# Attention probabilities spread over the partitions: keys four apart, two half-size batches of transfers per quarter

### What is the reference?

```python
# layer 0, per image; x2 is [512, 1024]
xn = group_norm(x2)                                    # 32 groups
qkv = einsum('oc,bct->bot', qkv_w, xn) + qkv_b
weight = softmax(einsum('bct,bcs->bts', q * scale, k * scale))
a = einsum('bts,bcs->bct', weight, v)                  # attend
out = (x2 + proj_w @ a + proj_b) / sqrt(2)
# layer 1: the same attention without the norm, then out + x
```

### What was edited?

The transpose takes the keys of a block four apart (key 4i + t of each 128) instead of 32 side by side. So block t's row i belongs on partition 4i + t, and one transfer takes 32 source partitions, four rows of 2 KB from each, to all 128 partitions. The buffers get the step of the quarter (b, two of them) as an outer dimension, and each half of a quarter is sent when its two units are transposed: four transfers of 256 KB for each half, eight for a quarter.

```diff
-        blocks = [sb(f"probs_blocks{i}", [P, 4, NB // 4, 2, 2, QUAD]) for i in range(3)]
-        pt = [sb(f"probs_t{i}", [P, 4, NC8, 2, 2 * QUAD]) for i in range(2)]
+        blocks = [sb(f"probs_blocks{i}", [P, 4, 2, NB // 4, 2, QUAD]) for i in range(3)]
+        pt = [sb(f"probs_t{i}", [P, 4, 2, NC8, 2, QUAD]) for i in range(2)]
...
-            return 16 * 16 * len([n for n in range(g + 1) if n % QUARTERS < SHUFFLED and n % 2 == g % 2])
+            return 8 * 16 * len([n for n in range(g + 1) if n % QUARTERS < SHUFFLED and n % 2 == g % 2])
...
-            return pt[u // 4 % 2][:, :, 4 * half:4 * half + 4, h, b * QUAD:(b + 1) * QUAD].rearrange("p a c i -> p c a i")
+            return pt[u // 4 % 2][:, :, b, 4 * half:4 * half + 4, h, :].rearrange("p a c i -> p c a i")
...
-                sp.wait_ge(blocks_ready, 1).then_inc(blocks_ready, -1)
-                if g > 1:
-
-                    sp.wait_ge(pt_used, max(g - 1, g // QUARTERS * QUARTERS))
-                for a in range(4):
-                    for to in range(4):
-                        sp.dma_start(pt[g % 2][to * QUAD:(to + 1) * QUAD, a].rearrange("p c h i -> p (c h i)"),
-                                     blocks[g % 3][a * QUAD:(a + 1) * QUAD, to].rearrange("p c h b i -> p (c h b i)")).then_inc(landed[g % 2], 16)
+                for b in range(2):
+                    sp.wait_ge(blocks_ready, 1).then_inc(blocks_ready, -1)
+                    if g > 1 and b == 0:
+
+                        sp.wait_ge(pt_used, max(g - 1, g // QUARTERS * QUARTERS))
+                    for a in range(4):
+
+                        sp.dma_start(pt[g % 2][:, a, b].rearrange("p c h i -> p (c h i)"),
+                                     blocks[g % 3][a * QUAD:(a + 1) * QUAD, :, b].rearrange("p t c h i -> p t (c h i)")).then_inc(landed[g % 2], 16)
...
-                        last = nc.tensor.matmul(out[h * D:(h + 1) * D, 0:256], vst[:, p, c, h * D:(h + 1) * D], pt[quarter % 2][:, :, c, h, :].rearrange("p a (b i) -> p b a i", b=2),
+                        last = nc.tensor.matmul(out[h * D:(h + 1) * D, 0:256], vst[:, p, c, h * D:(h + 1) * D], pt[quarter % 2][:, :, :, c, h, :].rearrange("p a b i -> p b a i"),
...
-                done = nc.vector.transpose(blocks[g % 3][:, :, :, u % 2, u // 2 % 2, :].rearrange("p t c i -> p c t i"), probs_of(layer, u).rearrange("p (c t i) -> p c t i", t=4, i=QUAD))
-                if u % 4 == 3:
+                done = nc.vector.transpose(blocks[g % 3][:, :, u // 2 % 2, :, u % 2, :].rearrange("p t c i -> p c t i"), probs_of(layer, u).rearrange("p (c i t) -> p c t i", t=4, i=QUAD))
+                if u % 2 == 1:
                     done.then_inc(blocks_ready, 1)
```

More of the change, by code:

```diff
@@ L209, in build @@
         FIRST_W = [("k", 0), ("q", 0), ("v", 0), ("v", 1)]
-        raw = blocks[0][:].rearrange("p t c h b i -> p (t c h b i)").rearrange("p (c t) -> p c t", c=KC)
+        raw = blocks[0][:].rearrange("p t b c h i -> p (t b c h i)").rearrange("p (c t) -> p c t", c=KC)
         def hi_count(layer, half, c):
@@ L220, in first_w @@
         def first_w(n):
-            return pt[0][:].rearrange("p a c h i -> p (a c h i)")[:, n * BANK:(n + 1) * BANK].rearrange("p (k m) -> p k m", k=KC)
+            return pt[0][:].rearrange("p a b c h i -> p (a b c h i)")[:, n * BANK:(n + 1) * BANK].rearrange("p (k m) -> p k m", k=KC)
         def w_tile(kind, pair, part):
@@ L272, in probs_of @@
             g = layer * QUARTERS + u // 4
-            return blocks[g % 3][:].rearrange("p t c h b i -> p (t c h b i)")[:, u % 4 * T:(u % 4 + 1) * T]
+            return blocks[g % 3][:].rearrange("p t b c h i -> p (t b c h i)")[:, u % 4 * T:(u % 4 + 1) * T]
         def turned_slot(layer, u):
```

### What does the profiler show before the change?

One profiled execution on the slowest core, in us unless ns is written; L12 is line 12 of the kernel. 1 busy time (PEld: TensorE's weight loads), 2 busy tenths in 40 slices (PEclk: granted clock), 3 DMA queues, 4 the chain that ended last, 5 costly groups with the idle time before them and its releaser, 6 DMA issues. The chain is left out here.

```text
span 454.9 us, 9119 instructions; the slowest of 8 cores (450.4 to 454.9 us)
## 1 busy us (share of the span) xinstructions
PE 421.0 (93%) x3012; PEld 316.6 (70%) x3012; DVE 361.3 (79%) x491; ACT 271.5 (60%) x463; POOL 247.0 (54%) x232
## 2 busy tenths in 40 slices
PE   0399999999999999799999999999999999999895
PEld 0279777776767667576877877777676776767683
DVE  3776878899997889978664597799999779999442
ACT  1566676566557667536544677666656666565354
POOL 1005677566546768745236467665664566765401
PEclk9999999999999999989999999999999999999899
DMA  8400499988897998998500059999888887789843
GB/s 208 117 2 0 117 222 222 216 204 196 208 205 177 233 205 210 217 195 199 133 0 1 12 138 223 212 218 217 203 200 194 198 203 176 179 186 204 190 133 122
DMA packets 30718, 76.13 MB, mean 167 GB/s; under 512 B 8656, under 2 KB 9680, under 8 KB 30672
## 3 DMA queue, kind: packets, MB, share of 16 engines
q1 hardware_dynamic: 26928, 68.73, 64.7%
q10 hardware_dynamic: 3744, 6.82, 6.2%
HBM read 10.51 MB, written 2.10 MB: 28 GB/s over the span
## 5 line engine op out<-in xcount | busy, mean ns | idle before, releaser
L838 POOL TENSOR_SCALAR probs<-probs,row_inv 128x1024 f32<-128x1024 f32 x120 | 135.3, 1129 | 126.0 <-POOLq L837 55.1
L638 DVE TENSOR_REDUCE neg_max<-ps_scores 128x1 f32<-128x1024 f32 x128 | 153.5, 1201 | 46.3 <-DVEq L637 46.2
L500 ACT ACTIVATE probs<-ps_scores,neg_max 128x1024 f32<-128x1024 f32 x120 | 134.3, 1119 | 70.8 <-ACTq L496 70.5
L654 DVE STREAM_TRANSPOSE probs_blocks<-probs 128x1024 f32<-128x1024 f32 x120 | 147.3, 1228 | 3.7 <-POOL probs L838 3.7
L414 PE MATMUL ps_small<-probs_t,v_pixels 128*64 128x256 f32 x1024 | 120.4, 390 | 5.7 <-issue 4.9
L383 PE MATMUL ps_scores<-k_heads,q_heads 64*128 64x512 f32 x768 | 106.2, 408 | 2.5 <-ACT probs L500 1.1
L414 PEld LDWEIGHTS ps_small<-probs_t,v_pixels 128*64 128x64 f32 x1024 | 75.3, 140 | 47.4 <-issue 16.7
L383 PEld LDWEIGHTS ps_scores<-k_heads,q_heads 64*128 64x128 f32 x768 | 67.6, 184 | 32.8 <-issue 11.9
L351 PE MATMUL ps_small<-xs,w_k 128*128 128x512 f32 x192 | 49.0, 406 | 4.2 <-DVE xs L738 3.8
L365 PEld LDWEIGHTS ps_small<-w_v,xs 128*128 128x128 f32 x384 | 46.8, 191 | 4.3 <-issue 4.3
L365 PE MATMUL ps_small<-w_v,xs 128*128 128x256 f32 x384 | 49.4, 286 | 0.0
(11 more groups left out here) (79 smaller groups left out, 358.2 us busy)
## 6 DMA issues: line engine op xcount, KB each, us to landing
probs_t<-probs_blocks SPq DMA_DIRECT2D x480, 128.0 KB, 2.9
w_stage<-w ACTq DMA_DIRECT2D x26, 256.0 KB, 4.5
acc<-x SPq DMA_DIRECT2D x8, 256.0 KB, 6.3
probs_t<-w SPq DMA_DIRECT2D x4, 256.0 KB, 10.2
y<-acc SPq DMA_DIRECT2D x4, 256.0 KB, 2.9
y<-acc SPq DMA_DIRECT2D x8, 128.0 KB, 1.9
w_stage<-w SPq DMA_DIRECT2D x2, 256.0 KB, 10.2
per_partition<-pm SPq DMA_DIRECT2D x1, 20.0 KB, 7.2
```

Source lines behind the costliest of these rows:

```text
L500: nc.scalar.activation(probs_of(layer, u), ps_s[n % SLOTS][:], ACT.Exp, bias=neg_max[:, u % 2:u % 2 + 1], accum_out=row_sum[:, u % 2:u % 2 ...
L638: nc.vector.tensor_reduce(neg_max[:, u % 2:u % 2 + 1], ps_s[(2 * layer * STEPS + u) % SLOTS][:], AX_X, ALU.max, negate=True).then_inc(max_ ...
L654: done = nc.vector.transpose(blocks[g % 3][:, :, :, u % 2, u // 2 % 2, :].rearrange("p t c i -> p c t i"), probs_of(layer, u).rearrange("p ...
L838: nc.gpsimd.tensor_scalar(probs_of(layer, u), probs_of(layer, u), row_inv[:, u % 8:u % 8 + 1], 1.0, ALU.mult, ALU.mult).then_inc(probs_rea ...
```

### What were the times without the change?

| | |
|---|---|
| time, median of 3 runs | 458.48 us (457.02 to 475.25) |
| the profiled execution: time | 456.61 us |
| the profiled execution: span of the slowest core | 454.9 us |
| PE busy | 421.0 us (93%) |
| DVE busy | 361.3 us (79%) |
| ACT busy | 271.5 us (60%) |
| POOL busy | 247.0 us (54%) |
| DMA moved | 76.13 MB, mean 167 GB/s |

### Did it help?

The kernel now needs 12.1% more time.

The changed kernel took 513.03 us (median of 4 runs, 512.83 to 513.20). Against the kernel before it is slower by 12.1%: the ratio is 1.1207 with a 95% interval of 1.1176 to 1.1239. Two of the four runs of the kernel before (475.25 and 472.22 us) were 3% and more above the other two, and like a run of 535.08 us further down they are left out of the ratios. The profiled execution took 513.13 us, with a span of 511.4 us on its slowest core, against 454.9 us before: 56.5 us more.

What follows compares the result with a forecast made beforehand. The prediction took TensorE to bound the kernel where the change acts, with transfers close behind. Early halves were to return about 2 us: 458.5 - 2 = 456.5 us, with nothing added for the spaced read; range 447 to 488 us.

Steps and rivals of the forecast that it cites:

- The step that failed: VectorE's transpose, 1228 ns, 120 times, reads 4-byte elements 16 bytes apart; the forecast sum adds no time for it.
- The sum of the prediction: Whole kernel: 458.5 us less about 2 us from early halves gives 456.5 us.
- its strongest way to the other side: On VectorE, the spaced read runs at half rate, transposes take up to 2.4 us, kernel about 550 us; a good third.
- its own price for the full penalty: VectorE: 361 + 147 = 508 us of work, plus some 45 us idle, makes about 550 us.
- The price of that branch: Half-rate read on VectorE: 147 us more work, about 550 us in all; half that penalty about 480 us.
- some 45 us: VectorE's idle time at the start, at the seam of the layers and at the end, added to its 508 us.
- TensorE as the bound before, the transfers close behind it: Where the change acts: TensorE busy 46.87 of 50 us between 150 and 200 us, DMA engines busy 0.95.
- late landings: TensorE's gaps ahead of matmuls reading the spread probabilities, 3.1 + 3.1 us in two stretches, come from transfers landing late.
- About 2 us from earlier halves and fewer issues: In the spread, 480 issues become 240 and first halves leave about a step earlier, returning about 2 us.
- a step earlier: In the spread, each first half of a quarter's transfers leaves about a step earlier.
- half as many issues take half the time: Spread's issues per quarter: sixteen of 592 ns are 9.5 us; eight are fewer.
- Rows of 2 KB move at the same rate: Spread transfers: 4 KB packets cost about 0.28 us of one engine, 2 KB about 0.14 us, so the rate should stay.

Runs made afterwards that it cites:

- a run of 535.08 us further down: Slowest of four runs of the kernel before with only the transpose's read changed to elements 16 bytes apart; median 513.22 us, ratio 1.1207.

### Why the prediction missed

The prediction was 456.5 us, range 447 to 488 us; measured were 513.03 us, slower by 12.1%. The main cause is the transpose's read: the change makes VectorE fetch its 4-byte elements 16 bytes apart, and one transpose of 128 x 1024 goes from 1228 to 2077 ns, 120 times. With that index order alone put into the kernel before, it took 513.22 us; with the packed order put back into the changed kernel, it took 455.05 us.

**The step that failed** is the one on that read. The sum of the prediction, 458.5 - 2 us, puts the cost of the spaced read at nothing. The prediction named that cost as its strongest way to the other side, but took full speed as the likeliest case and gave no reason for it, only the words that no row shows such a read. The runs show 849 ns more for each transpose in its place. A missing row is no evidence for full speed. It also gave slower by over 2% a chance of only 0.36, and a range that ended at 488 us, below both its own price for the full penalty (550 us) and the time measured.

The Trainium skill has a rule that bears on it, in "Advanced Engine Details and Errata", section "SBUF Cachelines": SBUF's lines are of 16 bytes, and at least two accesses to a line are needed for full performance. By that rule a read of 4-byte elements 8 bytes apart is free and one 16 bytes apart is not, and these runs agree: 1229 ns at 8 bytes, 2096 ns at 16, 2158 ns at 32. They show where the cost sets in, between 8 and 16 bytes; the lines themselves are not seen in a run.

**The price of that branch** was mis-sized as well, in two terms. The prediction let the whole transpose double, which made about 550 us of time. Measured are 849 ns more each by the records, 101.9 us in all, and not 1228 ns and 147 us. VectorE's busy time grew by 94.4 us (361.3 to 455.7). The records of all its instructions add up to 392.1 us before and 500.7 us after; 30.8 and 45.1 us of that are overlaps of neighbouring records, which the busy time counts once. The idle time that the prediction left VectorE, some 45 us at the start, between the layers and at the end, was too little: 511.4 - 455.7 = 55.7 us were found. With the measured 455.7 us of work and its own 45 us of idle time the prediction's sum gives 501 us.

**Why 101.9 us of work cost only 56.5 us of span.** Before, VectorE idled 454.9 - 361.3 = 93.6 us, 46.2 of them ahead of the row maxima, waiting for TensorE's scores. The longer transposes used up a part of that slack (those waits fell to 14.2 us, the whole idle time to 55.7 us), and what went beyond it lengthened the kernel: 94.4 us more of busy time less 37.9 us of idle time is 56.5 us. In the middle of a layer VectorE is now busy 50.00 of 50 us.

**TensorE as the bound before, the transfers close behind it:** this held. TensorE had two gaps ahead of the matmuls that read the spread probabilities, 4.9 us together. In the trace of the kernel before, each of them ends 0.09 us after a transfer of the spread has landed, so they were late landings as the prediction read them. With the new transfers and the packed read both are gone. TensorE gained less than that: its waits for exponentials ahead of the scores went from 1.9 to 5.3 us in the same kernel.

**About 2 us from earlier halves and fewer issues:** right in size, with its parts partly wrong. The kernel with the new transfers and the packed read is 0.51% faster than before (0.23% to 0.79%), about 2.3 us. But its first halves did not leave a step earlier, which is some 6 us. They were held up until the matmuls of two quarters before had read `probs_t`, and ScalarE signals that (L533). It is the second of these waits of the queue that issues the transfers, in that kernel:

```profile
SPq L307 <- SPq L307: 93.7, 11, 41.0
SPq L313 <- ACTq L533: 61.6, 26, 4.1
```

In the median the first transfer of a quarter left 1.3 us before the quarter's last transpose ended, where it had left 0.3 us after it, and the last one landed 10.8 us after that transpose instead of 13.8 us. Nor did half as many issues take half the time: one takes 1041 ns in the mean in place of 632, so a quarter's issues take 8.3 us in place of 10.1 us. Which of the parts brings it (rows of 2 KB over 128 partitions, half as many issues, or the early start) was not separated. In the full change it is lost, since TensorE no longer sets the time.

**Rows of 2 KB move at the same rate:** they cost nothing. From the queue's share, the transfers of that queue took 0.598 x 16 x 454.0 = 4344 us of the DMA engines with the new transfers and the packed read, against 0.647 x 16 x 454.9 = 4709 us before, for the same 68.7 MB. With the spaced read the difference is smaller: 0.562 x 16 x 511.4 = 4598 us with the new transfers, 0.570 x 16 x 511.2 = 4662 us with the old ones. Each figure is from one profiled execution.

### What carries over to other kernels?

Price the innermost distance of every engine operand that a change touches, not only its size: a re-ordering that looks like bookkeeping for a transfer cost 849 ns on each transpose here, while a distance of 8 bytes cost nothing. Where no row of the profile shows the new access, measure it with one changed index order in the old kernel before arguing about the rest. And compare the extra work of an engine with its idle time that can be used up: VectorE took 38 of 94 us out of its idle time, and the rest went straight into the time.

### What did the runs show of the hardware?

The cost of a spaced read looks like a step, not a slope, at the four distances measured. For a transpose of 128 x 1024 float32 from SBUF to SBUF: 1228 ns packed, 1229 ns at 8 bytes, 2077 to 2096 ns at 16 bytes, 2158 ns at 32 bytes. Nor is it a doubling: 849 ns over 1024 elements is 0.83 ns for each, on top of 1228 / 1024 = 1.20 ns. These are the lengths of the records, which overlap a little where one instruction follows another at once. There, from the start of a transpose to the start of the next instruction is 1152 ns packed and at 8 bytes 1153, at 16 bytes 1972 with the new transfers and 1973 with the old ones, and 2039 at 32 bytes. So the 19 ns between 2077 and 2096 are overlap, and the cost by this count is 820 ns.

Behind some of its waits TensorE also lost clock. This is the timeline of the changed kernel:

```profile
122.80 0.47 PE L437 MATMUL ps_small<-o_hi,w_o 128*128 128x256 f32 x1 [2.38 <-PEq L330]
...
124.28 2.57 PE L384 MATMUL ps_scores<-k_heads,q_heads 64*128 64x512 f32 x12
...
130.39 1.66 PE L384 MATMUL ps_scores<-k_heads,q_heads 64*128 64x512 f32 x12
```

Behind the gap of 2.38 us, twelve score matmuls took 2.57 us; twelve of the same shape took 1.66 us six microseconds later, without such a gap before them. The mean granted clock was 0.60 between 124.30 and 126.80 us, so that the first twelve ran in the main at 1.2 GHz, and 1.00, which is 2.4 GHz, between 130.40 and 132.00. On this core ten stretches ran at the lower level before the end of the span, each next to a TensorE gap of 1.9 to 2.4 us; on the profiled core of the kernel before there were two, next to gaps of 2.8 and 2.1 us. Over the span the mean clock fell from 0.991 to 0.964 on the profiled cores, and TensorE's busy time grew from 421.0 to 435.7 us. Here this follows from the waits and is not the cause of the longer time, as far as the trace shows: between 150 and 200 us the clock was 1.00 and VectorE was busy without a gap all the same.
